# Causal attention with query tiles of 64 tokens, every other one to each core, and masked key chunks last

**Trace summary.** One profiled execution on the slowest core, in us unless ns is written; L12 is line 12 of the kernel. 1 busy time (PEld: TensorE's weight loads), 2 busy tenths in 40 slices (PEclk: granted clock), 3 DMA queues, 4 the chain that ended last, 5 costly groups with the idle time before them and its releaser, 6 DMA issues.

```text
span 1488.7 us, 23145 instructions; the slowest of 8 cores (1487.7 to 1488.7 us)
## 1 busy us (share of the span) xinstructions
PE 1456.3 (98%) x8702; PEld 693.0 (47%) x8702; DVE 687.3 (46%) x1167; ACT 401.2 (27%) x436; POOL 109.5 (7%) x197
## 2 busy tenths in 40 slices
PE   5899999999999999999999999999999999999997
PEld 2344555555554455444444444444444444444443
DVE  0354777777774265312454222354221354212387
ACT  0102989999991044010000100000001000010022
POOL 7000000000000000111000101000011000111000
PEclk9999999999999999999999999999999999999999
DMA  9970111111129922867204777303776402767122
GB/s 140 179 123 15 30 30 30 21 25 30 30 53 222 198 81 32 136 112 117 43 1 67 112 118 115 56 1 51 120 113 113 72 1 43 117 107 117 29 105 122
DMA packets 40571, 120.13 MB, mean 81 GB/s; under 512 B 3856, under 2 KB 12176, under 8 KB 39056
## 3 DMA queue, kind: packets, MB, share of 16 engines
q0 software_dynamic: 33424, 98.68, 42.0%
q1 hardware_dynamic: 7040, 19.97, 4.1%
HBM read 208.91 MB, written 8.39 MB: 146 GB/s over the span
## 4 chain that ended last, share of the span: by engine, by line
PE 90%; DVE 4%; DMA 2%; issue 1%; POOL 1%; ACT 1%; DVEq 0%; ACTq 0%; POOLq 0%
PE Bk L650 41%; PE Bk L684 15%; PE Po L390 9%; PE Bk L545 7%; PE Pq L403 7%; PE Ps L363 4%; PE Bk L228 3%; PE Bk L235 3%; DMA Xf<-x 2%; DVE X L746 2%; DVE Tmp L743 1%; DVE Stat L599 1%; PE Pt L534 0%; PE Bk L244 0%; ACT ExpT L463 0%
## 5 line engine op out<-in xcount | busy, mean ns | idle before, releaser
L650 PE MATMUL Bk<-Xb,Wg 128*128 128x512 bf16 x1408 | 318.2, 379 | 0.0
L650 PE MATMUL Bk<-Xb,Wu 128*128 128x512 bf16 x1408 | 318.2, 379 | 0.0
L684 PE MATMUL Bk<-Wd,At 128*128 128x512 bf16 x1408 | 304.5, 379 | 0.0
L463 ACT ACTIVATE ExpT<-Ps 128x1024 bf16<-128x1024 f32 x288 | 283.5, 1023 | 29.6 <-PE Ps L363 18.5
L714 DVE SCALAR_TENSOR_TENSOR At<-Bk,Su,Gs 128x512 bf16<-128x512 f32 x88 | 66.1, 751 | 442.2 <-PE Bk L650 439.1
L694 ACT ACTIVATE Gs<-Bk,Sg 128x512 bf16<-128x512 f32 x88 | 60.5, 687 | 763.3 <-PE Bk L650 763.3
L684 PEld LDWEIGHTS Bk<-Wd,At 128*128 128x128 bf16 x1408 | 137.8, 98 | 166.1
L650 PEld LDWEIGHTS Bk<-Xb,Wu 128*128 128x128 bf16 x1408 | 137.7, 98 | 165.9
L650 PEld LDWEIGHTS Bk<-Xb,Wg 128*128 128x128 bf16 x1408 | 137.7, 98 | 165.7
L390 PE MATMUL Po<-ExpT,Vst 64*128 64x512 bf16 (+3 forms) x1536 | 151.3, 323 | 0.8 <-DVE AoT L495 0.6
L403 PE MATMUL Pq<-Xf,Wq 64*128 64x512 bf16 x960 | 130.3, 376 | 0.8 <-ACT Vst L301 0.8
(11 more groups left out here) (65 smaller groups left out, 708.7 us busy)
## 6 DMA issues: line engine op xcount, KB each, us to landing
Wg<-wg POOLq DMA_DIRECT2D x44, 512.0 KB, 10.4
Wu<-wu POOLq DMA_DIRECT2D x44, 512.0 KB, 12.6
Wd<-wd POOLq DMA_DIRECT2D x44, 512.0 KB, 6.9
Wq<-wq POOLq DMA_DIRECT2D x16, 512.0 KB, 6.3
X<-xt SPq DMA_DIRECT2D x4, 2048.0 KB, 66.2
out<-X SPq DMA_DIRECT2D x7, 1024.0 KB, 3.9
Xf<-x POOLq DMA_DIRECT2D x12, 512.0 KB, 54.0
Wo<-wo POOLq DMA_DIRECT2D x3, 2048.0 KB, 28.8
```

The costliest lines, as they stand in the source:

```text
L463: a.activation(ExpT[n % R][:], Ps[n % 2][:], AF.Exp, bias=np.float32(EXPB), scale=np.float32(0.125)).then_inc(s_e, 1)
L650: mm = t.matmul(out[:], w[:, dc * 128:(dc + 1) * 128], Xb[:, dc * NO + th * 512: dc * NO + (th + 1) * 512], start=(dc == 0), stop=(dc == 15))
L684: mm = t.matmul(Bk[4 + k % 4][:], At[s][:, tt * 128:(tt + 1) * 128], Wd[s][:, fq * 512:(fq + 1) * 512], start=(s == 0), stop=(s == GRP - 1))
```

**Timings so far.**

| | before |
|---|---|
| time, median of 3 runs | 1494.17 us (1493.58 to 1697.8) |
| profiled execution, its own time | 1490.25 us |
| its span, slowest of 8 cores | 1488.7 us (1487.7 to 1488.7) |
| TensorE busy | 1456.3 us, 98% |
| VectorE busy | 687.3 us, 46% |
| ScalarE busy | 401.2 us, 27% |
| score matmuls (L363), PV (L390), Q (L403), busy | 112.7, 151.3, 130.3 us |
| exponentials (L463) | 288 of 1023 ns, 283.5 us |
| attention, first to last exponential | 137.0 to 453.4 us of the span |

**Reference program.**

```python
q, k = rope(heads(x @ Wq)), rope(heads(x @ Wk))     # 32 query heads, 8 key heads, 64 wide
v = heads(x @ Wv)
scores = where(tril, q @ k.T / sqrt(64), -max)      # causal
x = layernorm(x + (softmax(scores) @ v) @ Wo)
x = layernorm(x + ((silu(x @ Wg.T) * (x @ Wu.T)) @ Wd.T))   # weights: (int - 128) * scale
```

**Patch.** Query tiles have 64 tokens, and the other core's sequence is shifted by 64. A key chunk (128 tokens) then has one masked tile of 64 columns where it meets the diagonal, and there are 8 such chunks a block, all used from their first row on. The units are cut anew, the exponential works on the width that a unit has, and masks work on tiles of 64 columns. The three tables and the order on VectorE are new.

```diff
-for _b, _us in ((0, [[(0, 0)], [(1, 0)], [(2, 1), (6, 3)], [(3, 1), (7, 3)], [(4, 2), (5, 2)]]),
-                (1, [[(_k, 0)] for _k in range(10)] + [[(10, 1), (14, 3)], [(11, 1), (15, 3)],
-                                                       [(12, 2), (13, 2)]])):
+for _b, _us in ((0, [[0], [1, 7], [2, 6], [3, 5], [4]]),
+                (1, [[_k] for _k in range(8)] + [[8], [9, 15], [10, 14], [11, 13], [12]])):
     for _us1 in _us:
...
+            _lo = max(_kc - 8 * _b, 0)
+            _segs.append((_kc, _lo, _o, 512 - 64 * _lo))
+            _o += 512 - 64 * _lo
+        UNITS.append((_b, _segs, [_s[2] // 64 for _s in _segs if _s[0] >= 8 * _b], _o))
...
-PV_AT = {0: (0, (8, 9, 10, 11, 12, 13, 14)), 1: (0, (15, 16, 17)), 2: (1, (16, 17)), 7: (1, (0, 1, 2, 3, 4)),
-         8: (0, (0, 1, 2)), 9: (0, (3, 4)), 14: (0, (5, 6, 7)), 15: (1, (5, 6, 7, 8, 9)),
-         16: (1, (10, 11, 12, 13, 14, 15))}
+PV_AT = {0: (0, (8, 11, 13, 14, 9, 16)), 1: (0, (15, 10, 12, 17)), 2: (1, (17, 14, 16, 15)), 8: (0, (0, 1, 2, 3, 4)),
+         9: (1, (3, 2, 1, 4, 0)), 14: (1, (5,)), 15: (0, (5, 7, 6)), 16: (1, (6, 7, 9, 10, 13, 11, 12, 8))}
-Q_AT = {1: (0, 1), 3: (1, 5), 4: (5, 8), 5: (8, 12), 6: (12, 16), 9: (16, 18), 10: (18, 21), 11: (21, 25),
-        12: (25, 29), 13: (29, 32)}
+Q_AT = {1: (0, 1), 3: (1, 4), 4: (4, 8), 5: (8, 11), 6: (11, 16), 7: (16, 17), 10: (17, 19), 11: (19, 24),
+        12: (24, 27), 13: (27, 32)}
...
 def _own_positions(half):
-    return np.concatenate([np.arange((2 * s + half) * 128, (2 * s + half + 1) * 128) for s in range(NT)])
+    return np.concatenate([np.arange((2 * s + half) * 64, (2 * s + half + 1) * 64) for s in range(NQT)])
...
-                                  qT[p % 2][64 * e:64 * e + 64, b * 512 + lo * 128:(b + 1) * 512],
+                                  qT[p % 2][64 * e:64 * e + 64, b * 512 + lo * 64:(b + 1) * 512],
...
-            a.activation(ExpT[n % R][:], Ps[n % 2][:],
+            width = UNITS[n % NU][3]
+            a.activation(ExpT[n % R][:].rearrange("p (e c) -> p e c", e=2)[:, :, 0:width],
+                         Ps[n % 2][:].rearrange("p (e c) -> p e c", e=2)[:, :, 0:width],
...
             for p in range(NP):
+                dve_mask(v, p, 0)
                 dve_mask(v, p, 1)
                 if p >= 1:
                     dve_norm(v, p - 1, 1)
+                dve_mask(v, p, 2)
                 dve_mask(v, p, 3)
                 dve_mask(v, p, 4)
                 dve_norm(v, p, 0)
                 if p < NP - 1:
                     dve_q_in(v, p + 1, 0, Pq[0][:])
-                dve_mask(v, p, 14)
+                dve_mask(v, p, 13)
                 if p < NP - 1:
                     dve_q_out(v, p + 1, 0)
+                dve_mask(v, p, 14)
+                dve_mask(v, p, 15)
+                dve_mask(v, p, 16)
+                if p < NP - 1:
                     dve_q_in(v, p + 1, 1, Pq[1][:])
-                dve_mask(v, p, 16)
                 dve_mask(v, p, 17)
...
```

More of the change, by code:

```diff
@@ L24 @@
 NT = 8
+NQT = 16
 GRP = 11
@@ L43 @@
 UNITS = []
-for _b, _us in ((0, [[(0, 0)], [(1, 0)], [(2, 1), (6, 3)], [(3, 1), (7, 3)], [(4, 2), (5, 2)]]),
-                (1, [[(_k, 0)] for _k in range(10)] + [[(10, 1), (14, 3)], [(11, 1), (15, 3)],
-                                                       [(12, 2), (13, 2)]])):
+for _b, _us in ((0, [[0], [1, 7], [2, 6], [3, 5], [4]]),
+                (1, [[_k] for _k in range(8)] + [[8], [9, 15], [10, 14], [11, 13], [12]])):
     for _us1 in _us:
[L48 to L54, removed]
+        _segs, _o = [], 0
+        for _kc in _us1:
+            _lo = max(_kc - 8 * _b, 0)
+            _segs.append((_kc, _lo, _o, 512 - 64 * _lo))
+            _o += 512 - 64 * _lo
+        UNITS.append((_b, _segs, [_s[2] // 64 for _s in _segs if _s[0] >= 8 * _b], _o))
 NU = len(UNITS)
@@ L59 @@
 R = 10
-PV_AT = {0: (0, (8, 9, 10, 11, 12, 13, 14)), 1: (0, (15, 16, 17)), 2: (1, (16, 17)), 7: (1, (0, 1, 2, 3, 4)),
-         8: (0, (0, 1, 2)), 9: (0, (3, 4)), 14: (0, (5, 6, 7)), 15: (1, (5, 6, 7, 8, 9)),
-         16: (1, (10, 11, 12, 13, 14, 15))}
-Q_AT = {1: (0, 1), 3: (1, 5), 4: (5, 8), 5: (8, 12), 6: (12, 16), 9: (16, 18), 10: (18, 21), 11: (21, 25),
-        12: (25, 29), 13: (29, 32)}
-WO_AT = {3: (0, 4), 4: (4, 7), 5: (7, 11), 6: (11, 12), 9: (12, 14), 10: (14, 17), 11: (17, 21), 12: (21, 25),
-         13: (25, 28), 14: (28, 30)}
+PV_AT = {0: (0, (8, 11, 13, 14, 9, 16)), 1: (0, (15, 10, 12, 17)), 2: (1, (17, 14, 16, 15)), 8: (0, (0, 1, 2, 3, 4)),
+         9: (1, (3, 2, 1, 4, 0)), 14: (1, (5,)), 15: (0, (5, 7, 6)), 16: (1, (6, 7, 9, 10, 13, 11, 12, 8))}
+Q_AT = {1: (0, 1), 3: (1, 4), 4: (4, 8), 5: (8, 11), 6: (11, 16), 7: (16, 17), 10: (17, 19), 11: (19, 24),
+        12: (24, 27), 13: (27, 32)}
+WO_AT = {3: (0, 3), 4: (3, 7), 5: (7, 10), 6: (10, 14), 10: (14, 16), 11: (16, 21), 12: (21, 24), 13: (24, 29),
+         14: (29, 30)}
 EARLY = 4
@@ L121, in build_program @@
     sk_d = nc.dram_tensor("sk", [128, S], F32, kind="ExternalInput").ap()
-    msk_d = nc.dram_tensor("msk", [128, 256], F32, kind="ExternalInput").ap()
+    msk_d = nc.dram_tensor("msk", [128, 128], F32, kind="ExternalInput").ap()
     out_d = nc.dram_tensor("out", [NT, 128, D], F32, kind="ExternalOutput").ap()
@@ L139, in build_program @@
         Ident = at("Ident", 384, 128, BF16)
-        Msk = at("Msk", 640, 256, BF16)
+        Msk = at("Msk", 640, 128, BF16)
         Stat = at("Stat", 1152, NT * 4 * 6, F32)
@@ L242, in pe_q @@
                 rhs = Xf[:, dc * S + b * 1024: dc * S + (b + 1) * 1024].rearrange(
-                    "p (s c) -> p s c", c=256)[:, :, 128:256]
-                mm = t.matmul(out.rearrange("p (s c) -> p s c", c=128),
+                    "p (s c) -> p s c", c=128)[:, :, 64:128]
+                mm = t.matmul(out.rearrange("p (s c) -> p s c", c=64),
                               Wq[p % 3][:, dc * 128:(dc + 1) * 128], rhs,
@@ L325, in dve_q_in @@
             v.wait_ge(s_q, 2 * p + b + 1)
-            cos = Ck[:, b * 1024:(b + 1) * 1024].rearrange("p (s c) -> p s c", c=256)[:, :, 128:256]
-            dve_rope_in(v, 16 + 2 * p + b, src, cos, 128)
+            cos = Ck[:, b * 1024:(b + 1) * 1024].rearrange("p (s c) -> p s c", c=128)[:, :, 64:128]
+            dve_rope_in(v, 16 + 2 * p + b, src, cos, 64)
         def dve_q_out(v, p, b):
-            sin = Sk[:, b * 1024:(b + 1) * 1024].rearrange("p (s c) -> p s c", c=256)[:, :, 128:256]
-            dve_rope_sin(v, 16 + 2 * p + b, sin, 128)
+            sin = Sk[:, b * 1024:(b + 1) * 1024].rearrange("p (s c) -> p s c", c=128)[:, :, 64:128]
+            dve_rope_sin(v, 16 + 2 * p + b, sin, 64)
             if p >= 2:
@@ L354, in pe_scores @@
         def pe_scores(t, p, u):
-            b, segs, parts = UNITS[u]
+            b, segs, parts, width = UNITS[u]
             n, gp = NU * p + u, p // 4
@@ L389, in pe_pv @@
                         v0 = kc * 768 + gp * 192 + 64 * e
-                        mm = t.matmul(Po[e][:, lo * 128:512], Vst[rows, v0:v0 + 128],
+                        mm = t.matmul(Po[e][:, lo * 64:512], Vst[rows, v0:v0 + 128],
                                       ExpT[n % R][rows, e * 512 + o:e * 512 + o + w],
@@ L401, in pe_q_half @@
                 rhs = Xf[rows, dc * S + b * 1024: dc * S + (b + 1) * 1024].rearrange(
-                    "p (s c) -> p s c", c=256)[:, :, 128:256]
-                mm = t.matmul(Pq[b][:].rearrange("p (s c) -> p s c", c=128),
+                    "p (s c) -> p s c", c=128)[:, :, 64:128]
+                mm = t.matmul(Pq[b][:].rearrange("p (s c) -> p s c", c=64),
                               Wq[p % 3][rows, dc * 128:(dc + 1) * 128], rhs,
@@ L474, in dve_mask @@
             step = parts[1] - parts[0] if len(parts) == 2 else 1
-            cols = ExpT[n % R][:].rearrange("p (e i c) -> p e i c", e=2, c=128)[:, :, parts[0]:parts[-1] + 1:step, :]
-            tri = Msk[:, 0:128].unsqueeze(1).unsqueeze(1).to_broadcast([128, 2, len(parts), 128])
+            cols = ExpT[n % R][:].rearrange("p (e i c) -> p e i c", e=2, c=64)[:, :, parts[0]:parts[-1] + 1:step, :]
+            tri = Msk[:, 0:64].unsqueeze(1).unsqueeze(1).to_broadcast([128, 2, len(parts), 64])
             v.tensor_tensor(cols, cols, tri, ALU.mult).then_inc(s_m, 1)
@@ L502, in dve_attn @@
             v.tensor_copy(Vst[:, 0:768].rearrange("p (g e c) -> p g e c", e=3, c=64)[:, :, 1, :],
-                          Msk[:, 128:192].unsqueeze(1).to_broadcast([128, 4, 64])).then_inc(s_one, 1)
+                          Msk[:, 64:128].unsqueeze(1).to_broadcast([128, 4, 64])).then_inc(s_one, 1)
             for p in range(NP):
+                dve_mask(v, p, 0)
                 dve_mask(v, p, 1)
@@ L914 @@
     }
-    tri = np.triu(np.ones((128, 128), np.float32))
+    tri = np.triu(np.ones((128, 128), np.float32))[:, 64:128]
     in_maps = []
@@ L922 @@
         else:
-            pos = np.maximum(np.arange(S) - 128, 0)
-            xk = np.concatenate([np.zeros((128, D), np.float32), x[b][0:S - 128]])
```

(5 more changed lines are left out.)

**Forecast.** It took TensorE to set the pace in attention: 10.3 us of columns removed less 7.0 us added, about 3.3 us saved, rounded to 4, giving 1,490 us, 8 times in 10 between 1,481 and 1,498.

**After the run.** About level: a run takes 0.3% less time than it did.

| | before | after |
|---|---|---|
| time, median | 1494.17 us | 1488.49 us (7 runs, 1487.15 to 1601.11) |
| ratio to before, 95% interval | | 0.997 (0.9957 to 0.9983) |
| profiled execution, its own time | 1490.25 us | 1488.04 us |
| its span, fastest to slowest core | 1487.7 to 1488.7 us | 1482.4 to 1486.5 us |
| attention, median of 8 cores | 319.0 us | 313.8 us |

Slower runs in which one die had a lower granted clock are left out of the ratio. Attention is measured here from the start of the first exponential to the start of the last PV matmul, core by core. It lost 5.2 us and what follows it 0.3 us. The stage ahead of it, which waits for loads, ended 1.3 us later in this profile (137.5 against 136.2 us, medians); the change has no load in it but a smaller mask.

What follows compares the result with a forecast made beforehand.

Steps and rivals of the forecast that it cites:

- the one that it put first: TensorE in attention: 1,536 columns fewer a head pair at 0.42 ns each, 0.64 us a head pair, 10.3 us saved in all.
- A floor for narrow matmuls: Scores and PV on TensorE: at least 0.107 us per pair of matmuls however narrow, adding 5.1 us over 48 passes.
- One more change of turn: PV on TensorE: turns change once more right behind a single score step, 0.12 us each, 1.9 us over sixteen.
- The gap at the first PV that "may close": TensorE ahead of a head pair's first PV: the gap may close as that PV comes one step later; unpriced.
- Slack on ScalarE: ScalarE in attention: loses half of two of its eighteen exponentials, which gives slack; left out of the sum.
- Masks off the path: VectorE in attention: four more mask operations lie off the path as long as it keeps up; left out of the sum.
- the slower case: VectorE masks the last five units behind the next pair's rope; 2 us wait per head pair, kernel about 1,526 us.

**Why the prediction was right, and where its sum was not.**

It forecast 1,490 us (1,481 to 1,498) and no change beyond 2%; the kernel took 1488.49 us, 0.997 of before. The main cause is the one that it put first: query tiles of 64 take 512 of 9,216 columns out of each of three passes of a head pair, and TensorE, busy nearly without a break in attention, sets the pace. Priced at 0.42 ns a column that was 10.3 us, and putting just these columns back, with all else as changed but for two exponentials, cost 10.0 us (1498.49 against 1488.49 us). Attention as a whole got only 5.2 us shorter. The prediction also charged 7.0 us that would be given back, in two terms, and both were mis-sized: the larger cost next to nothing, and waits that the sum did not hold took its place. About 4.8 us came back in the end (one core's sums, below). That this lay near 7.0 is luck; that the columns gain, and that a part of it is lost again, is not.

- **A floor for narrow matmuls, 5.1 us: wrong.** It was read from 0.11 us that eight PV pairs took beyond their columns, and laid on the two narrow ones. In the trace after, seven PV pairs with widths from 64 to 448 took 0.77 us for columns worth 0.75, and a 64-wide PV pair lost 5 ns beyond its columns in the mean of twelve head pairs (core 7). The new mix of widths costs well under 1 us there: between PV pairs of one turn and scores of one unit TensorE lost 2.80 us over all of attention before, and 2.84 after (on cores 0 and 3 it lost 1.0 and 1.8 us more, at least half of it a wait ahead of one PV unit). The 0.11 us was no cost of width. Start by start, the first 128-wide pair of that stretch held the array 0.055 us for 0.053 us of columns; 0.08 us stood ahead of the first PV pair of the block's last unit, a gap that three or four of the 16 head pairs have (cores 0, 3 and 7), with its cause open. The rows that would have told it stood right behind that stretch: three PV units with 1,536 columns, one pair 128 wide, began at 404.03 us, and the next scores 0.64 us later, exactly their columns:

```profile
404.67 0.40 PE L363 MATMUL Ps<-qT,kT 64*128 64x512 bf16 x2
```

The Trainium skill, "TensorE: Matmul & The Clock Gate", section "Back-to-back issue gap", gives a single matmul, taken by itself, a start-to-start time of its columns at 2.4 GHz plus about 2.5 ns, and one of 128 columns in a stream with weight loads a sustained 81 ns. The trace, though it has a stream with weight loads, agrees with the first form (a 128-wide pair, two matmuls side by side, took 53 ns of columns and 4 to 7 more in the mean) and, in matmuls of 64 rows as these are, not with the second.

- **One more change of turn, 1.9 us: too small.** Its price, 0.12 us, was about right, but there are two more that can be seen in the trace. PV has three where it had two, 0.32 us a head pair instead of 0.23, and the projection of the next queries (Q) has one, 0.12 us: 0.21 us more, some 3 us over the kernel.
- **The gap at the first PV that "may close", left out of the sum: it stayed.** Ahead of the first block's first PV, the place that was meant, the loss is 0.29 us a head pair where it was 0.24, with its cause open. Another grew: ahead of the second block's first PV the loss grew from 0.13 to 0.32 us a head pair, 3 us over the kernel. It is a wait for VectorE's norm: with the norm two steps shorter it fell to 0.04 us. Yet that won only 1.2 us in attention, because TensorE then ran into ScalarE: a 0.30 us wait for an exponential two units back took its place, and went when these exponentials were halved as well (attention 313.8 us with the change, 312.6 with the shorter norm, 310.1 with both; the last is one run). Two waits lay one behind the other.
- **Against these, two waits closed** that the prediction had not seen: 0.28 us a head pair ahead of the scores of each block's first unit, over 4 us in all. This is the work of the new tables: with the new tiles and the old tables 0.27 us was lost there again.
- **Slack on ScalarE, left out of the sum: right.** With all exponentials at their old length attention took 0.4 us more, and the kernel 1490.04 us. The 32 short exponentials are 0.43 us shorter each, 13.7 us on ScalarE, and all but 0.4 us of that was idle time gained.
- **Masks off the path: right.** Ten mask operations a head pair where there were six cost VectorE 5.9 us in all (36.6 against 30.7), and the 2 us wait of the slower case did not come.
- **Not seen at all:** in the last head pair two steps of the output projection moved ahead of the load that they need, and TensorE waited 1.4 to 2.8 us, differing from core to core. The slowest core sets the time. With these two steps put back the kernel took 1486.60 us; the intervals of the two ratios overlap (0.9942 to 0.9971, and 0.9957 to 0.9983).

So the gain is 10.2 us of columns, less 3.0 us of waits and turn changes in head pairs 2 to 15, 0.7 in the first and 1.1 in the last (one core's sums): 5.4 us. The new tables do their part in keeping it: with the new tiles and the old tables the kernel took 1490.05 us, and attention won 2.4 us instead of 5.2.

**What to carry to other kernels.**

Where one engine is busy without a break, price a change by that engine's own unit of work, and then look for the seams at which it hands over to others: here nearly half of the saving was lost again there, most of it in waits of 0.1 to 0.3 us that repeat sixteen times. Taking away one such wait tells little of its worth until the next one behind it is known. When a table is rearranged, ask of every step that moved forward whether its load, too, comes earlier.

**What the runs showed of the hardware.**

A 64-wide pair of matmuls, one in each half of the array, with its own weights, followed by the next after its columns (27 ns) and 5 ns more, though a weight load took 94 ns; the loads ran beside the matmuls ahead. A change of turn, where the program waits for the accumulation of the turn before, cost TensorE 0.10 to 0.12 us where one score step stood between the two turns, before and after; with more work between them it cost nothing that can be seen.

On core 3 the wait of 2.41 us for a load was dearer than its length. Windows there after the change (the clock is the third number from the end), and then one with the two steps later:

```profile
430.00:434.00 4.00, 4.00 (x52) 2.42 (x50) 3.13 (x7) 3.61 (x5) 0.53 (x1) 1.00 0.27 34
434.00:437.00 3.00, 0.76 (x8) 0.17 (x4) 2.23 (x6) 1.56 (x2) 0.00 (x0) 1.00 0.76 130
437.00:438.90 1.90, 1.73 (x10) 0.76 (x12) 0.00 (x0) 0.11 (x1) 0.00 (x0) 0.54 0.00 0
438.90:440.00 1.10, 1.10 (x10) 0.52 (x8) 0.00 (x0) 1.10 (x2) 0.00 (x0) 0.50 0.38 45
```

```profile
430.00:440.00 10.00, 9.09 (x106) 4.97 (x104) 6.34 (x14) 8.40 (x10) 0.53 (x1) 1.00 0.57 127
```

The granted clock fell to 0.50, the lower of its two levels (1.2 GHz), about when TensorE took up work again after an idle stretch, and was still there at 440 us; with the two steps later it stayed at 1.00. Four matmuls right behind the wait took 1.04 us that had taken 0.61 just before it. The length of the wait alone does not tell: core 5 waited 2.80 us at the same step, its clock stayed at 1.00, and the four matmuls took 0.61 us.
